# Pairwise interaction kernel: small copies issued by SyncE instead of ScalarE, turned items at fixed places, transposes before sums

## The edit

The six small DMAs of `fill_xe` move from ACT's program to SP's, and the table of their places is dropped: in SP's program the first set of chunk 0 stands among the loads of kernel slices, the sets 1 to 3 of a chunk ahead of the stores of its blocks, and set 0 of the next chunk between the stores of a chunk's two blocks. The turned items get fixed places in the chunk (`NAT_AT`), about every fourth or fifth item, the last at 54 instead of 57; the two of one row group may now stand among items of a later one. `FIRST_ITEM` is computed to suit. Some places of transposes change. Where transposes and sums stand behind the same item, PE does the transposes first.

```diff
-NAT_PLACES = {2: (1, 3), 3: (3, 6), 4: (3, 6), 5: (3, 8), 6: (3, 9), 7: (4, 11)}
+NAT_AT = {2: (4, 8), 3: (12, 17), 4: (21, 26), 5: (31, 36), 6: (41, 45), 7: (50, 54)}
...
+ITEMS = [item for _, item in standard]
+for q, places in NAT_AT.items():
+    for t, place in enumerate(places):
+        ITEMS.insert(place, ("nat", 2 * q, t))
...
-FOUR_AT = (-14, -9, -4, 2, 10, 18, 26, 34)
-FIRST_FOUR_AT = (-1, -1, 2, 6, 14, 18, 28, 40)
-XE_AT = (-4, 8, 20, 42)
-FIRST_XE_AT = (-1, 8, 20, 42)
+FOUR_AT = (-11, -7, -4, 2, 10, 18, 26, 34)
+FIRST_FOUR_AT = (-1, -1, 2, 5, 13, 18, 28, 40)
...
         @block.sync
+            def fill_xe(c, p):
+                a, b = 4 * p, 4 * p + 2
+                sp.wait_ge(hi_made, c * FOURS + 2 * p + 2)
+                if c or p:
+                    sp.wait_ge(products_done, (c * N_ITEMS if p else (c - 1) * N_ITEMS) + inner_item((p - 1) % 4) + 1)
+                low, high = slice(0, D), slice(D, P)
+                sp.dma_start(xe[low, 0, :], xt[high, b, :]).then_inc(xe_made, 16)
...
             for n in range(K_PARTS):
                 load_k(n)
+                if n == K_BEHIND_FOUR[0] + K_AHEAD - 1:
+                    fill_xe(0, 0)
...
             for c in range(CHUNKS):
+                for p in range(1, FOURS // 2):
+                    fill_xe(c, p)
                 for b in range(BLOCKS):
+                    if b and c + 1 < CHUNKS:
+                        fill_xe(c + 1, 0)
                     finish_block(c, b)
...
         @block.tensor
             for g in range(TOTAL):
                 contract(g)
+                for c, q in fours_at(g):
+                    transpose_four(c, q)
                 for u in units_at(g):
                     sum_unit(u)
-                for c, q in fours_at(g):
-                    transpose_four(c, q)
...
         @block.scalar
-            def fill_xe(c, p):
...
-                for c, p in xe_at(g):
-                    fill_xe(c, p)
```

More of the change, by code:

```diff
@@ L38 @@
 NAT_FIELDS = 2 * NAT_TWOS
-NAT_PLACES = {2: (1, 3), 3: (3, 6), 4: (3, 6), 5: (3, 8), 6: (3, 9), 7: (4, 11)}
-ITEMS = []
-FIRST_ITEM = []
+NAT_AT = {2: (4, 8), 3: (12, 17), 4: (21, 26), 5: (31, 36), 6: (41, 45), 7: (50, 54)}
+standard = []
 for q in range(FOURS):
-    FIRST_ITEM.append(len(ITEMS))
     a, b, p = 2 * q, 2 * q + 1, q // 2
-    if q in NAT_PLACES:
+    if q in NAT_AT:
         rows = [(("row", b, k), ("row", b, k + 1)) for k in range(0, NAT_TWOS, 2)]
@@ L52 @@
     at = len(rows) // 2 if q == FOURS - 1 else len(rows)
[L53 to L57, removed]
+    x3 = [(("x3", p - 1, None), ("x3", p, None))] if q % 4 == 3 else []
+    standard += [(q, item) for item in x3 + rows[:at] + inner + rows[at:]]
+ITEMS = [item for _, item in standard]
+for q, places in NAT_AT.items():
+    for t, place in enumerate(places):
+        ITEMS.insert(place, ("nat", 2 * q, t))
+FIRST_ITEM = [min([ITEMS.index(item) for r, item in standard if r >= q] + [place for r in NAT_AT if r >= q for place in NAT_AT[r]])
+              for q in range(FOURS)]
 N_ITEMS = len(ITEMS)
@@ L181, in fours_at @@
     return placed(FOUR_AT, FIRST_FOUR_AT, g)
-def xe_at(g):
-    return placed(XE_AT, FIRST_XE_AT, g)
 def is_nat(g):
@@ L383, in finish_block @@
                               .then_inc(dense_stored, 16)
+            def fill_xe(c, p):
[5 more added lines that the diff above has]
+                sp.dma_start(xe[low, 0, :], xt[high, b, :]).then_inc(xe_made, 16)
+                sp.dma_start(xe[low, 2, :], xt[low, b, :]).then_inc(xe_made, 16)
+                sp.dma_start(xe[high, 0::2, :], xt[high, b + 1:b + 2, :].broadcast_to([D, 2, CHUNK])).then_inc(xe_made, 16)
+                sp.dma_start(xe[low, 1::2, :], xt[low, a + 1:a + 2, :].broadcast_to([D, 2, CHUNK])).then_inc(xe_made, 16)
+                sp.dma_start(xe[high, 1, :], xt[low, a, :]).then_inc(xe_made, 16)
+                sp.dma_start(xe[high, 3, :], xt[high, a, :]).then_inc(xe_made, 16)
             def load_z(w):
```

## The program it belongs to

```python
e = jnp.stack([tbl_0[ids[:, 0]], ..., tbl_31[ids[:, 31]]], axis=1)      # 2048 x 32 x 64
row, col = np.triu_indices(32, k=1)
z = jnp.einsum('bni,oni,bno->bn', e[:, row], L0_rec_kernel, e[:, col])    # 2048 x 496
h = jnp.concatenate([z, dense_ctx], axis=1)                               # 2048 x 512
h = jnp.maximum(h @ W_top1 + b_top1, 0.0)
h = jnp.maximum(h @ W_top2 + b_top2, 0.0)
y = h @ W_top3
```

## The kernel as it stood

| | us |
|---|---|
| time, median of 3 (lowest, highest) | 818.34 (814.87, 820.5) |
| profiled execution: time, span | 826.06, 824.3 |
| PE busy | 729.7 (89%) |
| DVE busy | 653.1 (79%) |
| ACT busy | 500.2 (61%) |
| POOL busy | 494.2 (60%) |

### One profiled run, no edit

How to read it: one execution, slowest core, us unless ns; L and a number is a source line. 1 busy time by engine, 2 the same in 40 slices (tenths; PEclk the granted TensorE clock), 3 DMA queues, 4 the chain that set the end, 5 groups by cost and what they waited for, 6 DMA issues and landing times.

```text
span 824.3 us, 20763 instructions
## 1 busy us (share of the span) xinstructions
PE 729.7 (89%) x7600; PEld 489.2 (59%) x7600; DVE 653.1 (79%) x605; ACT 500.2 (61%) x3281; POOL 494.2 (60%) x518
## 2 busy tenths in 40 slices
PE   0277999989998998899989999899989999979998
PEld 0255666656656665656655666466656666556886
DVE  3576998989898896899798989789889988976321
ACT  4346845866577635875477558665686468654542
POOL 7777777777777777777677757774777550000000
PEclk9978999999999999999999999999999999989999
DMA  7721122222232222212222222221322221160100
GB/s 232 229 66 44 38 65 65 55 53 66 53 69 52 66 51 68 55 30 62 67 59 44 66 52 61 53 66 43 68 54 66 47 61 27 27 244 15 52 0 1
DMA packets 50334, 53.43 MB, mean 65 GB/s; under 512 B 16436, under 2 KB 37428, under 8 KB 50232
## 3 DMA queue, kind: packets, MB, share of 16 engines
q0 software_dynamic: 16384, 16.81, 9.6%
q10 hardware_dynamic: 19456, 16.79, 8.6%
q1 hardware_dynamic: 14392, 18.50, 6.9%
HBM read 31.07 MB, written 4.33 MB: 43 GB/s over the span
## 4 chain that ended last, share of the span: by engine, by line
PE 37%; ACT 28%; DVE 11%; issue 9%; ACTq 9%; POOL 3%; DMA 2%; DVEq 0%; SPq 0%
ACT product L602 24%; PE t_ps L491 12%; DVE product L736 10%; PE z_ps L505 10%; PE x_ps L461 3%; PE t_ps L481 3%; POOL nat L438 2%; ACTq L618 2%; ACT x_hi L590 2%; ACTq L617 2%; PE t_ps L540 2%; PE t_ps L542 2%; PE t_ps L541 2%; ACTq L616 2%; ACTq L615 1%
## 5 line engine op out<-in xcount | busy, mean ns | idle before, releaser
L736 DVE TENSOR_TENSOR product<-t_ps,xt 128x1024 f32<-128x1024 f32 x368 | 431.9, 1216 | 64.3 <-PE t_ps L491 63.2
L438 POOL DMA_INDIRECT landing<-tbl,ids_sb x384 | 367.7, 958 | 140.0 <-issue 113.7
L602 ACT ACTIVATE product<-product 128x64 f32<-128x64 f32 x1536 | 368.2, 244 | 97.0 <-DVE product L736 77.8
L491 PE MATMUL t_ps<-x_hi,k_hi 64*128 64x256 f32 x1600 | 255.9, 315 | 41.4 <-DVE product L736 21.8
L602 ACT ACTIVATION_READ_ACCUMULATOR product<-product 128x1 f32 x1536 | 291.7, 190 | 0.0
L491 PEld LDWEIGHTS t_ps<-x_hi,k_hi 64*128 64x128 f32 x1600 | 156.2, 190 | 136.2 <-DVE product L736 74.2
L491 PE MATMUL t_ps<-x_hi,k_lo 64*128 64x256 f32 x1600 | 230.9, 283 | 0.0
L491 PE MATMUL t_ps<-x_lo,k_hi 64*128 64x256 f32 x1600 | 230.7, 283 | 0.0
L505 PE MATMUL z_ps<-product,selector 128*32 128x512 f32 x1600 | 197.2, 609 | 0.3 <-DVE product L736 0.3
L491 PEld LDWEIGHTS t_ps<-x_hi,k_lo 64*128 64x128 f32 x1600 | 157.1, 191 | 1.1
L491 PEld LDWEIGHTS t_ps<-x_lo,k_hi 64*128 64x128 f32 x1600 | 157.1, 191 | 0.0
(11 more groups left out here) (45 smaller groups left out, 401.7 us busy)
## 6 DMA issues: line engine op xcount, KB each, us to landing
xe<-xt ACTq DMA_DIRECT2D x128, 64.0 KB
xe<-xt ACTq DMA_DIRECT2D x64, 128.0 KB
k_raw<-kern SPq DMA_DIRECT2D x15, 512.0 KB, 4.6
landing<-tbl,ids_sb POOLq DMA_INDIRECT x384
z_scratch<-z_stage SPq DMA_DIRECT2D x16, 256.0 KB
z_raw<-z_scratch SPq DMA_DIRECT2D x4, 1024.0 KB, 9.9
nat<-tbl,ids_sb POOLq DMA_INDIRECT x128, 2.4
z_scratch<-dense_t SPq DMA_DIRECT2D x64, 2.0 KB
```

The costliest lines, as they stand in the source:

```text
L438: pool.indirect_dma_start(out=to[:, t, a, :], out_offset=None, in_=tables[f][:, :], in_offset=bass.IndirectOffsetOnAxis(ap=ids_sb[:, c * T ...
L491: last = pe.matmul(t_ps[:, g % T_SLOTS, group, half, :], k[n // K_STEPS][rows, n % K_STEPS, :], x[rows, (c * FOURS + two // 2) % X_SLOTS, ...
L602: last = act.activation(place, place, ACT.Copy, accum_out=z_nat[:, t, block % 2, row:row + 1])
L736: dve.tensor_tensor(out, t, x, op=ALU.mult).then_inc(products_done, 1)
```

## Forecast, written ahead of the run

The prediction took DVE's multiplications, 1.2 us each and 62 to a chunk, as the bound between 35 and 750 us, so DVE's waits count: 818.3 - 21 - 17 + 25 = 805 us, range 786 to 821 us.

## Timing with the edit

The edit cost 2.3% of the run time.

The changed kernel takes 840.66 us (median of 4 runs, 829.98 to 845.94) against 818.53 us before: a ratio of 1.0232, with a 95% interval of 1.0128 to 1.0336. It became slower, by 1.3% to 3.4%.

The account below looks back on a forecast made before the run.

Parts of the forecast that it names:

- DVE's waits as what sets the pace: Between 35 and 750 us DVE's multiplications set the pace, 1.2 us each; its 65.2 us of waits for PE count.
- The copies behind the dense rows: After chunks 1, 3 and 5 the next chunk's second copies follow 16 dense rows; DVE waits 8.5 us each, 25 us added.
- The boundaries between chunks: At seven chunk boundaries, copies off ACT and an earlier last turned item give back some 3 us each, 21 us.
- Small waits that go: Transposes ahead of sums on PE and evenly spread turned items take perhaps 17 us of DVE's other small waits.
- The rival that was named for a slower kernel: Copy waits of some 4 us also at four boundaries and starts, only 5 us of small waits go: 833 us; slower 0.15.

## Review

### Why the prediction was wrong

The prediction was 805 us (786 to 821) and the kernel took 840.66 us, against 818.53 before. Two things cost the time, each about as much, and each was shown by taking it away from the changed kernel. First, in chunks 2, 4 and 6 the second set of small copies of x, which an item of DVE needs, stands behind the stores of 16 dense rows in SP's program: with the dense rows behind those copies the kernel took 814.08 us, 26.6 us less. Second, the new places of the items moved the first item that needs a new `x_lo` (the low part of four more fields) one item forward (7 to 6, 23 to 22), while DVE still made that `x_lo` two items behind the transposes: with it made one item earlier for these two groups the kernel took 816.78 us, 23.9 us less. With both it took 794.66 us, 3.1% faster than before.

- **DVE's waits as what sets the pace: right.** Less DVE's waits before its multiplications, chunks 1 to 6 take 75.9 to 76.5 us in the changed kernel and in every kernel that was tried; the changed kernel's own go from 85.3 us (no wait for copies, 1.55 us before item 7) to 95.7 (both waits at their longest), and those of the kernel with both causes taken away take 83.0 us (no wait for copies, 0.53 us before item 7). Before, they took 77.3 to 78.7 us, as DVE also waited for ACT's `x_hi` ahead of its `x_lo` (19.2 us in all, 9.6 in the changed kernel), a gain that the forecast had no term for.
- **The copies behind the dense rows, forecast as 25 us in three chunks: right in mechanism, and in size partly by luck.** In chunk 2 SP sent the rows for 10.52 us (228.92 to 239.44), the copies followed until 243.37, and DVE stood until 245.35. Moving the rows took 26.6 us off the median. A single wait was shorter than the 8.5 us forecast (4.04, 4.70 and 3.00 us): in chunk 2 the copies were there at 245.35 and not at 248.2, as 2.0 us and not 3.9 passed behind the last issue, and DVE came to them at 241.31, later than reckoned. But the wait left PE behind: another 2.85, 2.84 and 1.93 us followed five items later (0.44 us without the wait for copies), and PE's granted clock, at 0.50 behind the first wait, had no term in the forecast. In total chunk 2 was 8.05 us longer than without it. Free of the other cause the size is plainer: with `x_lo` made earlier, these three chunks were 6.8, 7.8 and 7.5 us longer than chunk 5, and moving the rows took the same 22.1 us off the median (816.78 to 794.66).
- **The boundaries between chunks, forecast as 21 us back: right in direction, too large.** The seven waits before item 3 fell from 27.0 us (3.19, 2.70, 6.36, 5.26, 3.20, 3.19, 3.14) to 11.8 (1.67 to 1.69 each), so 15.3 us came back. The forecast counted 3 us for each and showed a wait of 6.36 us, but that one and the 5.26 stood behind PE at a lowered granted clock (0.50 from 314.8 to 316.5 us, 0.59 on average from 402.2 to 406.4); the other five were 2.70 to 3.20 us. The reason given, that both the copies on ACT and the late turned item hold up the sums, was only half needed: with the new places and the copies on ACT again the wait was still 1.67 us, and with the old places and the copies on SP it was 1.88. Either one alone is enough.
- **Small waits that go, forecast as 17 us: this step failed.** The prediction took evenly spread items and transposes ahead of sums for a gain without following the one dependence that they shift. Apart from the boundaries DVE's waits for PE rose, from 38.2 us (65.2 less 27.0) to 79.9 (91.7 less 11.8), and to 52.3 (64.0 less 11.7) in the kernel with the dense rows behind the copies, where DVE had no wait for the copies and the clock stayed up in chunks 1 to 6. The order on PE did nothing (841.42 us with the old order). The places did: item 6 now needs the `x_lo` that DVE makes behind item 4, so PE loses its lead there (1.74 us), and the batch of sums behind item 6 (1.93 us) then falls into the gap, so that DVE waits 1.55 us before item 7 at the full clock and 3.2 us at half of it. Before, the first item that needs this `x_lo` was 7, behind those sums, so PE had work while it waited. At items 22 and 23 the sums stood behind the first item before as well, and only the item of lead was lost. With `x_lo` made one item earlier the wait before item 7 was 0.53 us. The new places of the first transposes of a chunk were not tried alone.
- **The rival that was named for a slower kernel, 833 us: near the measured time, by another route.** It put waits for the copies, some 4 us each, at the boundaries without dense rows as well. There are none: of DVE's four waits for copies, 12.2 us in total, three are those above and the fourth is 0.5 us in chunk 0. The part of it that came true is that the small waits brought no gain.

The three parts of the change pull apart. The copies moved to SP alone, in the kernel before, took 808.0 us although they stand behind the dense rows there too (waits of 6.26, 6.67 and 5.91 us), because chunks 1, 3 and 5, without dense rows ahead, fell to 81.9 us from 85.1 to 88.5. The new places and PE order alone, with the copies on ACT, took 813.21 us. Against the kernel before, measured beside them, these are small gains, 1.4% and 0.8%. Together they are a loss: both mend the same boundary wait (1.88 and 1.67 us are left of it), so that gain counts once, while the waits that each brings, for the copies and for `x_lo`, both stay.

Left open: in the profiled execution of the changed kernel PE's granted clock fell to 0.50 (1.2 GHz) around items 7 and 23 also in chunks 3 and 5, which have no wait for copies, and that cost 3.3 us in each (88.64 and 88.61 against 85.30 us). That execution was the longest of four, but the kernel with the old order on PE, profiled at 841.62 us, near the changed kernel's median, shows the same in chunk 3 (88.78 us, waits of 3.16 and 3.15 us), though not in chunk 5 (85.50). In chunk 3 of the changed kernel PE had stood mostly idle shortly ahead of each fall (busy for 0.28 us from 321.4 to 323.1, and again from 345.2 to 346.9). The kernel with the dense rows behind the copies kept the full clock in chunks 1 to 6, in the fastest of its ten executions. Whether the waits in the chunks ahead bring those falls about wasn't tried, so how much of the 26.6 us, or of the 4.5 us by which the two edits don't add up, is the clock is not settled.

### What to carry to other kernels

When DMA issues move to another engine, read that engine's program in order, and ask which bulk of issues stands ahead of the one that the bottleneck waits for: here 16 rows of 2 KB were worth 26.6 us, and exchanging the two was enough. When items are re-placed, follow for each item what must be made before it and how many items of lead are left; one item less, at an item with a batch of other work behind it on the same engine, cost nearly as much as the misplaced stores (23.9 us).

Two edits that remove the same wait don't add; run each alone before crediting the pair.

### What the hardware showed that was not expected

- The price of issuing a DMA didn't go by its bytes: in the changed kernel 16 dense rows of 2 KB took SP 10.52 us in chunk 2, 0.66 us each, while a 256 KB block of z took 0.37 us and a 64 KB copy of x 0.46 to 0.61 us (medians). The Trainium skill, "DMA: Bandwidth & Descriptors", section "Issuing engines are not separate DMA queues", says that starting DMAs on several engines only saves the sequencer's time to start them, "which is usually small relative to the DMA itself". The runs fit the first half: at the new places of the items the time was the same with the copies issued by ACT or by SP ahead of the dense rows, 813.21 and 814.08 us. The second half speaks of the usual DMA; how long one row of 2 KB took to land no run here shows, but the issuing of the sixteen, 10.52 us, was what the copies behind them waited for.
- A short stretch at the half clock doubled a wait behind PE: in the changed kernel the same wait of DVE before item 7 was 1.55 us in chunk 1, at a granted clock of 1.00, and 3.24 us in chunk 3, where the granted clock was 0.50 from 324.4 to 327.8 us, and the two stretches of 3.4 us around items 7 and 23 made that chunk 3.3 us longer than the 85.3 us of chunk 1.
- One wait was followed by the next. While DVE stood for the copies at item 13 of the changed kernel's chunk 2, PE, its slots full, waited 3.47 us; behind that its granted clock was at half from 245.9 to 252.7 us, the batch of sums took 3.51 us instead of 1.93, and DVE waited 2.85 us again at item 18, where it waited 0.44 us in the kernel without the wait for copies. PE's rows in the changed kernel's timeline, and the window with the granted clock (the length of the window, busy us and number of instructions of PE, PEld, DVE, ACT and POOL, the granted clock, the DMA share and GB/s):

```profile
246.63 0.58 PE L505 MATMUL t_ps<-x_hi,k_hi 64*128 64x256 f32 x2 [3.47 <-DVE product L734]
...
249.50 3.51 PE L519 MATMUL z_ps<-product,selector 128*32 128x512 f32 x16
```

```profile
245.90:252.70 6.80, 6.07 (x34) 2.71 (x34) 5.20 (x5) 0.00 (x0) 4.98 (x6) 0.50 0.12 28
```

The long batch of sums lies inside the window at 0.50, between the two waits of DVE.
